# Late cross-attention of a two-layer decoder with column tiles over key chunks, and four changes of order

## Chip, cores and metric

The kernel runs on the 8 cores of one Trainium2 chip. Each core computes two of the 16 sequences by itself, with the same program; nothing is exchanged between cores. The metric is the device time of the slowest core in microseconds (us), as the median of several executions.

## The reference

The input x is 16 x 56 x 128, the context 16 x 1500 x 128. Two decoder layers follow one another, each of three blocks behind a layer normalisation, and each block is added to x:

```
x = x + self_attention(layernorm(x))         # 16 heads of 8 channels, rotary tables in layer 0, biases in layer 1
x = x + cross_attention(layernorm(x), ctx)   # layer 0: 16 heads of 64 with a score bias; layer 1: 16 heads of 8
x = x + feed_forward(layernorm(x))           # layer 0: experts choose their tokens; layer 1: 8 gated experts
```

The block that the change rewrites is the cross-attention of layer 1 ("late"). For each sequence and each head of 8 channels:

```
scores = einsum('bhqd,bhkd->bhqk', qh, kh) / sqrt(8)      # 56 queries x 1500 keys
weight = softmax(scores, axis=-1)
attn   = einsum('bhqk,bhkd->bhqd', weight, vh)
out    = concat(attn) @ W_o.T + b_o
```

## The kernel before

All eleven stages are written out by hand, engine by engine, with semaphores between them; order within an engine's program is the order of execution. The stages are: normalisation 0 and self-attention 0 (the opening), normalisation 1, cross-attention 0, normalisation 2, the sparse experts, normalisation 3, self-attention 1, normalisation 4, the late cross-attention, normalisation 5 and the dense experts. `B` is 2 (sequences of a core), `S` 56 queries, `S2` 1500 keys in `NC` = 12 chunks of `KC` = 125, or in `NKB` = 3 blocks of `KB` = 500.

**Late cross-attention.** The heads are taken in quads of four. A step `i` (0 to 7, `STEPS` = 8) is one sequence `i // 4` and one quad `i % 4`. The queries of a quad are spread over 4 x 56 = 224 columns (`QS`), each head in its own channels (`late_spread`, on VectorE for quad 0 and on GpSimd for the others, both sequences of a quad one after the other). A loop over `g` runs on TensorE, VectorE and ScalarE, six `g` to a step:

- `maxima(g)` (L914): one matmul of 112 query rows against 500 keys into one of three PSUM banks, and a VectorE `tensor_reduce` of that bank (L1127). After six of them `split_maxima` (L1135 to L1137) writes the negated row maxima as a high and a low part, and `turn_maxima` (L928) turns them into two rows of the query operand; ScalarE copies these in (`place_maxima`, L1087).
- `scores(k)` (L944), `LAG` = 10 behind: two key chunks of 125 keys as rows, 224 queries as columns, in two alternating banks; ScalarE takes the exponential of both chunks (`exps`, L1101) into `late_p[i]`.
- Sums of the exponentials: GpSimd adds chunks 0 to 6 (six additions a step, L1075), VectorE adds the others (L1161, 24 in all), and TensorE multiplies the partial sums by ones (`sum_up`, L951).
- `product(b, c)` (L968): four matmuls of 32 columns of weights each, side by side in the array, one for each quad, for one key chunk `c` of one sequence. It needs the exponentials of all four quads of that sequence, so seven `late_p` buffers are kept (two of them in the area of the expert weights) and all 12 products of a sequence stand behind its fourth step. Twelve of them, and 12 more for the second sequence, lie at g = 39 and later.
- `normalise(b)` divides on VectorE (L1142, L1143); `warm(n)` is n matmuls whose result nobody reads (L289); the output projection is L1032.

**Other places that the change touches.** At the start SyncE loads x, the identity, and the four projection matrices of self-attention 0 in one transfer (L1457, 256 KB); ScalarE's queue loads `cols` (biases), then two pieces of `consts` (L1519), of which the second (`HALF_MASK` on) is 41.5 KB. VectorE waits for both pieces and for `cols` before the keys of self-attention 0. It copies two bias columns over 112 columns each (`sa_bv`, `xa_bv`, L1566, L1567) in the opening. `norm_tensor(pe, 1, idle=(8, 4))` puts eight such idle matmuls ahead of the transpose of normalisation 1 (L302). `sparse_prepare` (L1192 to L1202) stands in VectorE's program between the last copies of cross-attention 0 and its addition to X (L825); GpSimd fills two rows of the late keys with ones at that time (`late_ones`, L1042) and then computes a low part of the late keys (L860). In self-attention 1 ScalarE loads the table of Sqrt (L393) and then copies value pieces 1 to 3 out of PSUM (L883); TensorE's value piece 3 (L876) waits for the copy of piece 1, and the output matmul (L363) stands behind piece 3. In normalisation 4 ScalarE copies the value pieces 4 and 5 ahead of the late queries (L1082). The weights of the dense experts come in four transfers of 1 MB, one after the sparse experts and three when the late buffers in their area are free.

## Time and profile before

| what | us |
|---|---|
| median of 3 runs (lowest to highest) | 230.0 (229.79 to 230.63) |
| the profiled execution's own time | 229.9 |
| its span on the slowest core (core 5); all cores | 228.1; 225.0 to 228.1 |
| TensorE busy, VectorE busy, ScalarE busy, GpSimd busy | 214.2, 151.4, 128.1, 87.5 |
| chain that ended last: TensorE, VectorE, ScalarE | 67%, 21%, 5% |

The span is from the first to the last instruction of one core. Times within it are from its start. Starts of matmuls are recorded and their ends are modelled, so the cost of one is read from the distance between starts.

### The profile page before, as it was taken

The page shows a single profiled execution, that of the slowest core. Times are in us where ns is not written, and L with a number is a line of the kernel's source. Part 1 is how long each engine was busy: PE and PEld are TensorE (multiplying, and loading weights), DVE is VectorE, ACT ScalarE, POOL GpSimd, SP SyncE. Part 2 cuts the span into 40 slices and gives each one's busy share as a digit, 9 for nine tenths or more (in the row PEclk, how much of TensorE's full clock was granted, in tenths as well). Part 3 has the DMA queues.
Part 4 walks back from the last instruction along what each step waited for, and adds up shares of the span by engine and source line. Part 5 has one row for each costly group of instructions (what it writes and reads, how often), then busy time and mean ns, then how long its engine had stood idle before and what let it go on. Part 6 is the DMA issues. An engine that isn't in the chain of part 4 may idle for free.

```text
span 228.1 us, 4435 instructions; the slowest of 8 cores (225.0 to 228.1 us)
## 1 busy us (share of the span) xinstructions
PE 214.2 (94%) x1657; PEld 172.0 (75%) x1657; DVE 151.4 (66%) x391; ACT 128.1 (56%) x262; POOL 87.5 (38%) x99
## 2 busy tenths in 40 slices
PE   8799999999999999989989987999999999999995
PEld 7398855888899888889766656867776666668994
DVE  2353588876799598567566455399999797644422
ACT  5157655666466475647357487705787254633853
POOL 1065399960000001600830651054888676620000
PEclk9889999999999999999999999999999799999999
DMA  6999832005991303000000499990000001950000
GB/s 127 273 287 232 271 127 113 0 0 78 333 341 36 35 2 46 0 3 0 1 3 0 92 217 218 212 255 7 3 0 0 3 0 34 310 214 0 0 4 10
DMA packets 5577, 22.18 MB, mean 97 GB/s; under 512 B 1626, under 2 KB 2106, under 8 KB 4276
## 3 DMA queue, kind: packets, MB, share of 16 engines
q1 hardware_dynamic: 5124, 21.80, 35.4%
q8 instruction: 13, 0.21, 0.4%
q10 hardware_dynamic: 432, 0.10, 0.2%
q14 instruction: 8, 0.07, 0.1%
HBM read 17.22 MB, written 0.06 MB: 76 GB/s over the span
## 4 chain that ended last, share of the span: by engine, by line
PE 67%; DVE 21%; ACT 5%; issue 3%; DMA 2%; SPq 0%; DVEq 0%; ACTq 0%
DVE ctxT L1127 8%; PE PS L560 8%; PE PS L583 5%; PE PS L549 4%; PE PS L289 4%; PE PS L968 4%; PE PS L585 4%; PE PS L584 4%; PE PS L551 4%; PE PS L550 4%; PE PS L1360 3%; PE PS L944 3%; PE PS L1369 3%; DMA proj<-in_proj 2%; PE PS L533 2%
## 5 line engine op out<-in xcount | busy, mean ns | idle before, releaser
L682 ACT ACTIVATE HL<-PS 125x512 fp32r<-125x512 f32 (+1 forms) x48 | 25.2, 543 | 28.0 <-PE PS L560 28.0
L759 DVE TENSOR_TENSOR HL<-PS,HL 125x512 fp32r<-125x512 f32 (+1 forms) x48 | 29.2, 622 | 10.8 <-ACT HL L682 8.2
L743 DVE CUSTOM_DVE_ANT_0 plain<-PS,plain,consts 128x500 f32<-128x500 f32 x42 | 30.8, 735 | 8.4 <-PE PS L551 7.9
L289 PEld LDWEIGHTS PS<-ones 128*128 128x128 f32 x190 | 28.2, 213 | 5.7 <-issue 3.4
L289 PE MATMUL PS<-ones 128*128 128x128 f32 x190 | 30.9, 302 | 1.4 <-DVE eps L1563 1.1
L1127 DVE TENSOR_REDUCE ctxT<-PS 112x1 f32<-112x500 f32 x48 | 30.1, 671 | 1.5 <-PE PS L914 1.3
L560 PEld LDWEIGHTS PS<-consts,plain 128*125 128x125 f32 x168 | 25.2, 186 | 2.7 <-ACT plain L693 0.3
L560 PE MATMUL PS<-consts,plain 128*125 128x128 f32 x168 | 26.0, 272 | 0.0
L1042 POOL MEMSET HL<- 2x6000 f32 x2 | 10.2, 5098 | 41.0 <-PE PS L551 41.0
L693 ACT ACTIVATE plain<-plain,sums 128x1500 f32<-128x1500 f32 x14 | 21.6, 1546 | 5.8 <-DVE sums L751 5.7
L1101 ACT ACTIVATE plain<-PS 125x448 f32<-125x448 f32 x36 | 18.4, 545 | 9.2 <-PE PS L944 8.5
L1075 POOL TENSOR_TENSOR ctxT<-ctxT,plain 125x224 f32<-125x224 f32 x30 | 21.8, 726 | 4.3
L944 PE MATMUL PS<-HL 98*125 98x256 f32 x96 | 21.4, 309 | 0.5 <-ACT plain L1101 0.2
L914 PE MATMUL PS<-HL 96*112 96x500 f32 x48 | 20.6, 431 | 0.7 <-DVE ctxT L1127 0.4
L944 PEld LDWEIGHTS PS<-HL 98*125 98x125 f32 x96 | 15.9, 192 | 7.0 <-issue 4.5
L583 PE MATMUL PS<-HL 125*128 125x512 f32 (+1 forms) x48 | 20.1, 418 | 0.7 <-DVE HL L759 0.6
L549 PE MATMUL PS<-HL 128*128 128x500 f32 x42 | 19.4, 461 | 0.8 <-DVE sums L743 0.5
L585 PE MATMUL PS<-HL 125*128 125x512 f32 (+1 forms) x48 | 17.6, 366 | 0.0
L584 PE MATMUL PS<-HL 125*128 125x512 f32 (+1 forms) x48 | 17.5, 365 | 0.0
L550 PE MATMUL PS<-HL 128*128 128x500 f32 x42 | 16.3, 389 | 0.0
L551 PE MATMUL PS<-HL 128*128 128x500 f32 x42 | 16.3, 388 | 0.0
L549 PEld LDWEIGHTS PS<-HL 128*128 128x128 f32 x42 | 7.9, 188 | 5.5 <-DVE sums L743 3.7
(224 smaller groups left out, 401.5 us busy)
## 6 DMA issues: line engine op xcount, KB each, us to landing
weights_area<-in_experts SPq DMA_DIRECT2D x8, 1024.0 KB, 12.0
HL<-HL SPq DMA_DIRECT2D x20, 187.5 KB, 3.9
ctxT<-in_ctx_T SPq DMA_DIRECT2D x2, 750.0 KB, 17.4
plain<-in_bias SPq DMA_DIRECT2D x2, 750.0 KB, 18.0
weights_area<-in_ctx_V SPq DMA_DIRECT2D x2, 750.0 KB
weights_area<-in_fold SPq DMA_DIRECT2D x1, 1024.0 KB, 8.4
vo_w<-in_vo SPq DMA_DIRECT2D x1, 1024.0 KB, 26.7
HL<-plain SPq DMA_DIRECT2D x4, 187.5 KB, 3.9
```

Of the source, the lines that this page charges most:

```text
L289: nc.tensor.matmul(PS[:, bank, 0:128], ones[:, :], ones[:, :], start=True, stop=True)
L549: nc.tensor.matmul(dst, q_hi, kH[b][:, c], start=True, stop=False)
L550: nc.tensor.matmul(dst, q_hi, kL[b][:, c], start=False, stop=False)
L551: nc.tensor.matmul(dst, q_lo, kH[b][:, c], start=False, stop=True).then_inc(m["scores"], 1)
L560: mm = nc.tensor.transpose(PS[0:KC, 2 + k % 3, j * 128:(j + 1) * 128], prob[GA * g + j][:, k * KC:(k + 1) * KC], ident)
L583: nc.tensor.matmul(dst, v_hi, p_hi, start=k == 0, stop=False)
L584: nc.tensor.matmul(dst, v_lo, p_hi, start=False, stop=False)
L585: nc.tensor.matmul(dst, v_hi, p_lo, start=False, stop=k == NC - 1).then_inc(m["pv"], 1)
L743: nc.vector.tensor_tensor_reduce(prob[s][:, j * KB:(j + 1) * KB], PS[:, at % 2, 0:KB], bias_tile[s // GA][j], head_scale[:, s:s + 1], LOWE ...
L759: nc.vector.tensor_tensor(pL[k % 3][:, 0:width(g)], PS[0:KC, 2 + k % 3, 0:width(g)], pH[k % 3][:, 0:width(g)].bitcast(fp32), ALU.subtract) ...
L944: mm = nc.tensor.matmul(PS[0:KC, SCORE_BANKS[k % 2], a * QCOLS:(a + 1) * QCOLS], late_k[b][:, j * S2 + c * KC:j * S2 + (c + 1) * KC], late ...
L1127: nc.vector.tensor_reduce(late_part[i % 2][:, u // NKB, u % NKB:u % NKB + 1], PS[0:2 * S, g % 3, 0:KB], AX, ALU.max).then_inc(m["mx"], 1)
```

## The change

In the late cross-attention a product is now one step (one sequence and quad) and four key chunks: the four column tiles of the array hold the 32 value columns of one quad for four different chunks, and three such groups of four, accumulated, cover the 12 chunks. The result is a partial product in each of four tiles; it is kept by ScalarE (`keep_products`), and at the end of a sequence TensorE adds the four tiles of each quad with a 0/1 matrix `combine` (`gather`). The sums of the exponentials go the same way (`sum_chunks`, `sum_last`, `keep_sums`, two VectorE copies at the end). The exponentials of a step are used up within two or three steps, so three `late_p` buffers do, none in the area of the expert weights, and the dense experts' weights are loaded at once. The maxima are reduced two banks at a time, with four banks. GpSimd now makes seven additions for each of steps 0 to 6, VectorE one; step 7 has none. `late_spread` is one sequence at a time. The warm matmuls before a turn and two at the end are gone.

The four changes of order: (1) the query and key matrices of self-attention 0 are loaded by ScalarE's queue ahead of all others, and `cols` last; (2) the copies of `sa_bv` and `xa_bv` go into `sparse_prepare`, where `combine` is made too, and normalisation 1 has 2 idle matmuls for 8; (3) value pieces 1 and 2 of self-attention 1 are copied before the table load; (4) the last value piece is copied by VectorE instead of ScalarE.

```diff
-        late_p = [PA.take(KC, NC * QS).rearrange("p (c q) -> p c q", c=NC) for i in range(SLOTS)]
+        late_p = [slots[i % P_SLOTS] for i in range(STEPS)]                      # P_SLOTS = 3
...
@@ late_tensor
-                if g >= 3:
-                    pe.wait_ge(m["mx"], g - 2)
-                nc.tensor.matmul(PS[0:2 * S, g % 3, 0:KB], ...
+                if g % 2 == 0 and g >= 4:
+                    pe.wait_ge(m["mx"], g // 2 - 1)
+                nc.tensor.matmul(PS[0:2 * S, g % 4, 0:KB], ...
-                if i >= 2:
-                    warm(2, TURN_BANK)
                 pe.wait_ge(m["nmsplit"], i + 1)
+                if i >= 3:
+                    pe.wait_ge(m["sum_kept"], i - 2)
+            def by_tiles(bank, at, weights, x, first, last):
+                for t in range(4):
+                    mm = nc.tensor.matmul(PS[32 * t:32 * t + 32, bank, at:at + QS], weights(t), x(t), start=first, stop=last)
+                return mm
+            def product(i, n):
+                if n == 0 and i:
+                    pe.wait_ge(m["pv_kept"], i)
+                pe.wait_ge(m["exp"], STEP * i + 2 * n + 2)
+                by_tiles(PV_BANK, 0, lambda t: late_v[i // 4][:, 4 * n + t, 32 * (i % 4):32 * (i % 4) + 32],
+                         lambda t: late_p[i][:, 4 * n + t, :], n == 0, n == 2).then_inc(m["pv"], 1)
+            def sum_chunks(i):
+                if i:
+                    pe.wait_ge(m["sum_kept"], i)
+                pe.wait_ge(m["nmrow"], min(i + 3, STEPS))
+                pe.wait_ge(m["added"], POOL_ADDS * (i + 1))
+                pe.wait_ge(m["added2"], i + 1)
+                x = (late_p[i][:, NC - 2, :], late_p[i][:, NC - 1, :], late_acc2[i % 3], late_acc[i % 3])
+                by_tiles(TURN_BANK, SUM_COLUMN, lambda t: ones[0:KC, 0:32], lambda t: x[t], True, True)...
+            def gather(bank, at, b, quads):
+                for j in quads:
+                    mm = nc.tensor.matmul(PS[32 * j:32 * j + 32, bank, at:at + QS], combine[:, :],
+                                          late_part_sums[4 * b + j][:, at:at + QS], start=True, stop=True)
+                q, v = (g - LAG) // STEP, (g - LAG) % STEP                       # in the loop over g, TURN = 3
+                if v == 2 and q >= 1:
+                    product(q - 1, 2)
+                    if q >= 2:
+                        sum_chunks(q - 2)
+                if v == 5 and 0 <= q < LAST:                                     # LAST = 7
+                    product(q, 0)
+                    product(q, 1)
+                if g == STEP * STEPS + TURN:
+                    ...
+                    gather(ALL_PV[0], 0, 0, range(4))
+                    gather(ALL_SUMS[0], QS, 0, range(4)).then_inc(m["all_sums"], 1)
+                if q == LAST and v == 3:
+                    product(LAST, 0)
+                    sum_last(0)
+                if q == LAST and v == 5:
+                    product(LAST, 1)
+                    sum_last(1)
+            sum_chunks(LAST - 1)
+            sum_last(2)
+            product(LAST, 2)
+            ...
+            gather(ALL_PV[1], 0, 1, range(3))
+            pe.wait_ge(m["norm"], 1)
+            gather(ALL_SUMS[1], QS, 1, range(3))
+            pe.wait_ge(m["sum_kept"], LAST + 1)
+            gather(ALL_SUMS[1], QS, 1, (3,)).then_inc(m["all_sums"], 1)
+            pe.wait_ge(m["pv_kept"], LAST + 1)
+            gather(ALL_PV[1], 0, 1, (3,)).then_inc(m["all_pv"], 1)
+            warm(8, 4)
@@ late_gpsimd
-                for c in range(1, ADDED):
+                for c in range(1, POOL_ADDS + 1):                                # POOL_ADDS = 7, steps 0 to 6
@@ late_scalar
+            def keep_products(i):
+                act.wait_ge(m["pv"], 3 * (i + 1))
+                nc.scalar.activation(late_part_sums[i][:, 0:QS], PS[:, PV_BANK, 0:QS], ACT.Copy)...
+            def keep_sums(i):
+                act.wait_ge(m["sum"], i + 1)
+                nc.scalar.activation(late_part_sums[i][:, QS:2 * QS], PS[:, TURN_BANK, SUM_COLUMN:SUM_COLUMN + QS], ...
+                if i >= P_SLOTS and at == 0:                                     # in exps
+                    act.wait_ge(m["pv"], 3 * (i - P_SLOTS + 1))
+                    act.wait_ge(m["sum"], i - P_SLOTS + 1)
+                if v == 3 and q >= 1:                                            # in the loop over g
+                    keep_products(q - 1)
+                    if q >= 2:
+                        keep_sums(q - 2)
@@ late_vector
+            def maxima(p):
+                i, at = p // NKB, 2 * (p % NKB)
+                dve.wait_ge(m["mxmm"], 2 * p + 2)
+                bank = 2 * (p % 2)
+                nc.vector.tensor_reduce(late_part[i % 2].rearrange("p s w -> p (s w)")[:, at:at + 2],
+                                        PS[0:2 * S, bank:bank + 2, 0:KB], AX, ALU.max).then_inc(m["mx"], 1)
@@ sparse_prepare
+            dve.wait_ge(ld_cols, 16)
+            nc.vector.tensor_copy(sa_bv, cols[:, C_BV:C_BV + 1].broadcast_to([128, T]))
+            nc.vector.tensor_copy(xa_bv, cols[:, C_XBV:C_XBV + 1].broadcast_to([128, T]))
             chain.link(dve, nc.vector.memset(gate_rows[:, 0:256], 2.0))
...
+            chain.link(dve, nc.vector.tensor_reduce(combine[:, :], ident.rearrange("p (t c) -> p c t", t=4), AX, ALU.add))
             chain.link(dve, nc.vector.tensor_reduce(slot_col, own_slot, AX, ALU.add))
@@ self_scalar
+            if l:
+                gap(1, 3)
             nc.scalar.preload_act_table(ACT.Sqrt)
-            gap(1, 4)
+            gap(3 if l else 1, 4)
@@ SyncE, ScalarE, TensorE programs
-            sp.dma_start(proj[:, 0:W_SA1], t["proj"][:, 0:W_SA1]).then_inc(ld_sa0, 16)
+            sp.dma_start(proj[:, 2 * D:W_SA1], t["proj"][:, 2 * D:W_SA1]).then_inc(ld_sa0, 16)
+            act.dma_start(proj[:, 0:2 * D], t["proj"][:, 0:2 * D]).then_inc(ld_qk0, 16)
+            act.dma_start(consts[:, ROPE_Q:ROPE_K], ...)
             nc.scalar.preload_act_table(ACT.Sqrt)
+            act.dma_start(consts[:, HALF_MASK:CONSTS], ...)
             act.dma_start(cols[:, :], t["cols"]).then_inc(ld_cols, 16)
-            norm_tensor(pe, 1, idle=(8, 4))
+            norm_tensor(pe, 1, idle=(2, 4))
-            norm_scalar(act, 4, ACT.Exp, values=(4, 5))
+            norm_scalar(act, 4, ACT.Exp, values=(4,))
+            late_values_vector(dve, 5)
```

## Rows read from the trace of the kernel before

**Rows 1.** Head of the page: span, instructions, spans of the cores.
```profile
span 228.1 us, 4435 instructions; the slowest of 8 cores (225.0 to 228.1 us)
```
**Rows 2.** Chain that ended last, core 5, opening: start, length, what.
```profile
1.63 5.17 DMA proj<-in_proj
...
19.58 1.98 PE PS L289 x16
```
**Rows 3.** The same view of core 0, opening.
```profile
1.68 6.23 DMA consts<-in_consts
```
**Rows 4.** Timeline, VectorE, normalisation 1: start, length, engine, line, operation [idle before].
```profile
20.00 0.35 DVE L268 TENSOR_SCALAR xhat<-X,stats 112x128 f32<-112x128 f32 x1
```
**Rows 5.** Timeline, VectorE, end of cross-attention 0.
```profile
113.76 1.11 DVE L1202 COPY vo_w<-consts 8x256 f32<-8x256 f32 x1
```
**Rows 6.** Timeline, GpSimd, the same stretch.
```profile
109.64 5.09 POOL L1042 MEMSET HL<- 2x6000 f32 x1
114.81 1.24 POOL L860 TENSOR_TENSOR HL<-plain,HL 128x500 fp32r<-128x500 f32 x1
```
**Rows 7.** Timeline, VectorE, late stage, its small operations.
```profile
162.40 0.52 DVE L1137 TENSOR_TENSOR ctxT<-ctxT 112x2 f32<-112x2 f32 x1
...
170.76 0.66 DVE L1136 CAST ctxT<-ctxT 112x2 fp32r<-112x2 f32 x1
```
**Rows 8.** Timeline, GpSimd, late stage.
```profile
166.07 0.67 POOL L1075 TENSOR_TENSOR ctxT<-plain 125x224 f32<-125x224 f32 x1
...
170.73 0.67 POOL L1075 TENSOR_TENSOR ctxT<-plain 125x224 f32<-125x224 f32 x1
```
**Rows 9.** Timeline, ScalarE, self-attention 1 and normalisation 4.
```profile
140.27 1.28 ACT L393 ACT_TABLE_LOAD   x1
141.57 1.09 ACT L883 ACTIVATE vo_w<-PS 125x512 f32<-125x512 f32 x2
...
146.38 1.09 ACT L883 ACTIVATE vo_w<-PS 125x512 f32<-125x512 f32 x2
```
**Rows 10.** Timeline, TensorE, self-attention 1.
```profile
142.22 1.14 PE L876 MATMUL PS<-proj,ctxT 128*125 128x128 f32 x8 [0.89 <-ACT vo_w L883]
```
**Rows 11.** Timeline, VectorE, start of the late stage.
```profile
147.73 0.33 DVE L1120 SCALAR_TENSOR_TENSOR ctxT<-PS,cols,ctxT 32x112 fp32r<-32x112 f32 x1 [1.41 <-ACT ctxT L1082]
...
153.97 3.60 DVE L1127 TENSOR_REDUCE ctxT<-PS 112x1 f32<-112x500 f32 x6
...
158.37 3.60 DVE L1127 TENSOR_REDUCE ctxT<-PS 112x1 f32<-112x500 f32 x6
```
**Rows 12.** Timeline, TensorE, late stage.
```profile
155.67 0.41 PE L944 MATMUL PS<-HL 98*125 98x256 f32 x2
...
182.57 0.40 PE L944 MATMUL PS<-HL 98*125 98x256 f32 x2
182.81 0.39 PE L914 MATMUL PS<-HL 96*112 96x500 f32 x1
...
186.54 0.55 PE L928 MATMUL PS<-consts,ctxT 112*2 112x112 f32 x4
...
190.76 0.72 PE L944 MATMUL PS<-HL 98*125 98x256 f32 x4
...
192.95 0.54 PE L928 MATMUL PS<-consts,ctxT 112*2 112x112 f32 x4
...
201.37 0.56 PE L951 MATMUL PS<-ctxT,ones 125*32 125x224 f32 x8
...
206.00 1.13 PE L1032 MATMUL PS<-late_wo,vo_w 128*112 128x128 f32 x8
```
**Rows 13.** Chain that ended last, core 5, late stage.
```profile
186.61 0.47 PE PS L928 x4
...
196.26 1.65 PE PS L968 x32
```
**Rows 14.** Busy time by stretch, core 5: us, PE, PEld, DVE, ACT, POOL, PEclk, DMA, GB/s.
```profile
176.00:190.00 14.00, 13.80 (x132) 9.48 (x135) 12.46 (x31) 6.40 (x13) 9.86 (x14) 0.88 0.01 1
```

More of the change, by code:

```diff
@@ L203, in decoder_kernel @@
         late_qHL = spare.take(3 * QUAD, 4 * T).rearrange("p (j t) -> p j t", j=4)
-        late_acc = [spare.take(KC, HQ).rearrange("p (j q) -> p j q", j=4) for b in range(B)]
+        late_acc, late_acc2 = ([spare.take(KC, QS) for i in range(3)] for n in range(2))
         late_inv = spare.take(128, QS)
-        late_acc2 = inv_area[0:KC, 0:HQ].rearrange("p (j q) -> p j q", j=4)
         late_part = [spare.take(2 * S, 2 * NKB).rearrange("p (s w) -> p s w", s=2) for i in range(2)]
@@ L235, in decoder_kernel @@
         names = ("kmm kfull klo vmm vev wo ones qp qhi qlo qset_dve qset_pool mxmm mx nmsplit nmtr nmrow "
-                 "sc exp pv added added2 sum norm out").split()
+                 "sc exp pv pv_kept sum sum_kept added added2 all_sums all_pv norm out").split()
         la = {n: sem(f"late_{n}") for n in names}
@@ L947, in scores @@
                 mm.then_inc(m["sc"], 1)
-            def sum_up(x, first, last):
-                for j in range(4):
-                    mm = nc.tensor.matmul(PS[32 * j:32 * j + 32, SUM_BANK, 0:QS], ones[0:KC, 0:32], x(j),
-                                          start=first, stop=last)
-                return mm
-            def product(b, c):
-                if c == 0:
-                    if b:
-                        pe.wait_ge(m["mx"], STEP * STEPS)
-                    else:
-                        pe.wait_ge(m["qlo"], 4)
-                        pe.wait_ge(m["vev"], 3 * B)
-                pe.wait_ge(m["exp"], STEP * (4 * b + 3) + c // 2 + 1)
-                for j in range(4):
-                    r = slice(32 * j, 32 * j + 32)
-                    mm = nc.tensor.matmul(PS[r, PV_BANKS[b], 0:QS], late_v[b][:, c, r],
-                                          late_p[4 * b + j][:, c, :], start=c == 0, stop=c == NC - 1)
-                mm.then_inc(m["pv"], 1)
```

207 lines of the change are left out of this document (93 added, 114 removed).

## The prediction

> **What bounds the kernel now.** I read the page's head, then the chain of waits from end to end, then the timelines of the engines around each of the five places that the diff touches, and last the same places on other cores.
>
> The span of the slowest core is 228.1 us [rows 1]; 229.9 - 228.1 = 1.8 us lie around it. The median of the runs shown (230.0) is 0.1 above this execution, so I work from 229.9 and add 0.1 at the end. The stretches from the end of the opening to cross-attention 0's last copy, the sparse experts, and all behind the late stage are not edited; they move as a whole.
>
> - Opening: the chain goes through the projection weights, 5.17 us from issue, landing at 6.80, and later through 1.98 us of idle matmuls ahead of a transpose [rows 2]. On core 0 the chain goes through the mask piece of `consts` instead, 6.23 us, landing at 7.91 [rows 3].
> - End of cross-attention 0: VectorE's last copy of `sparse_prepare` runs 113.76 to 114.87 [rows 5], and only then is X added to. VectorE is the bound there, not TensorE.
> - Self-attention 1: TensorE stands 0.89 us for a ScalarE copy that is behind a table load [rows 9, 10].
> - Late stage, 147.73 to 206.00 [rows 11, 12]. In its first half VectorE sets the pace: two steps' first maxima lie 158.37 - 153.97 = 4.40 us apart [rows 11]. In the second half TensorE does: from one turn to the next 192.95 - 186.54 = 6.41 us [rows 12], because the 24 products of both sequences lie there.
>
> **Opening: the query and key weights alone, on another queue.** The keys could start at about 5.2 us instead of 6.84. But VectorE waits for both pieces of `consts` before its first operation, and the mask piece is issued third on its queue, at 1.68 us, as before. It landed at 7.91 on core 0 [rows 3]. The same bytes go over the same engines, and 128 KB now stand ahead of it in its own queue. So the late one is now the mask piece, and I take 0.0. Ends: -1.4 if the piece comes early enough; +0.8 if the 128 KB delay it.
>
> **Normalisation 1: 2 idle matmuls for 8.** The eight end at 19.58 + 1.98 = 21.56 [rows 2], while xhat is ready at 20.00 + 0.35 = 20.35 [rows 4]. Two of them (0.5 us) end at 20.08, so the transpose starts on xhat, near 20.4, and normalised x lands 0.95 us sooner. The 32 query matmuls behind it need only this. I take -0.95; ends -1.2 and 0.
>
> **The copies of two bias columns and `combine` in `sparse_prepare`.** Here I look for what is late next. L1202 copies 256 elements in 1.11 us [rows 5] and ends at 114.87. GpSimd's memset ends at 109.64 + 5.09 = 114.73 [rows 6]. In the late stage the CAST from SBUF to SBUF of two elements takes 0.66 us and ends at 171.42; GpSimd's addition beside it ends at 170.73 + 0.67 = 171.40 [rows 7, 8]. So a VectorE copy from SBUF to SBUF waits until GpSimd's running instruction is over. In the changed kernel the first such copy is `sa_bv`, at 112.55 (before four operations that did not wait), not the last one. It will stand until 114.73, and everything else follows: about 0.15 for it, 0.15 for the second copy, then memset, scan, product, two reductions and the last copy at some 0.3 each. That is 114.73 + 2.1 = 116.8. GpSimd's next instruction is there from 114.81 to 116.05 [rows 6], and a two-input VectorE operation on SBUF took 0.52 us beside such a one [rows 7]; if either the second copy or the scan waits for it, the end is 117.7 to 118.0. I take 117.8 for 114.87: +2.9. Ends: +0.6, the two copies and the reduction at their own length if nothing waits; +3.2, both waits.
> The Trainium skill ("SBUF — State Buffer", section "Who interferes with whom") says that copy and cast can take the pair of ports that VectorE shares with GpSimd, whoever starts first keeps it for the whole instruction, and that an operation with two SBUF inputs contends only with a GpSimd instruction that reads SBUF. The trace agrees on the copies (1.11 and 0.66 us). By that rule alone the scan waits for L860 if the second copy slipped through, so both branches end near 117.8; by the copies' rows alone the lower branch (116.8) stays open.
>
> **Self-attention 1: two copies ahead of the table load.** The first copy starts at 140.27 instead of 141.57 [rows 9]. TensorE was free 0.89 us before 142.22 [rows 10] and starts piece 3 there, near 141.3, less a little as the copy (0.55 us) is done at 140.85. The output matmul behind it then waits for VectorE's division, done at 142.2, and ends near 142.7 instead of 143.8. I take -1.1; ends -0.9 and -1.2.
>
> **Normalisation 4: the last piece on VectorE.** The two copies take 1.09 us [rows 9] and the late queries stand behind them; one of them goes to VectorE, idle then. The first L1120 comes 0.45 earlier; ends 0 and -0.55.
>
> **The late stage, from L1120 on.** Before: 147.73 to the output projection at 206.00 [rows 11, 12]. 1.4 of that is a clock drop: granted clock 0.88 over 176 to 190, so 0.12 x 14 = 1.7 at most [rows 14]. I leave 1.4 in on both sides.
> - *To the first scores* (g = 10): 155.67 - 147.73 = 7.94 before. One spread fewer ahead of the maxima (0.35), a pair instead of two reductions (1.1 us for 2 x 0.6), but the first pair waits for two matmuls. 7.35: -0.6.
> - *g = 10 to 47*: 190.76 - 155.67 = 35.1 before, 33.7 without the drop. After: a score pair or a maximum costs 182.81 - 182.57 = 0.24 [rows 12], a turn 0.47, four column tiles 1.65 / 4 = 0.41 [rows 13]. A full step has 12 x 0.235 + 0.47 + 4 x 0.41 = 4.93 us. To this comes what the sum leaves out: draining the tiles before a full matmul, waits for an exponential. In the 6.41 us from turn to turn there are 9 x 0.235, one turn, 6 groups of tiles and two idle matmuls (0.5), 5.55; 0.8 are left over. With 0.7, a step costs 5.65. Steps 0 and 1 have fewer groups: 5.3 + 5.2 + 4 x 5.65 + 1.1 (two `g` more) = 34.2: +0.5. VectorE (three pairs of 1.1, the split, one addition: 4.2) and GpSimd (seven additions at (170.73 - 166.07) / 6 = 0.78, 5.4 a step [rows 8]) stay below TensorE. GpSimd starts after the first exponential, 8.5 after L1120, and its 49 additions end at 46.5; the sum that needs the last one is due at 50.8. So it is 4 us from being the bound.
> - *g = 48 to 57*: 201.37 - 190.76 = 10.6 before. After: 10 x 0.235 + 0.47 + 12 x 0.41 = 7.7, and 1.6 of leftover (before 1.8): 9.3: -1.3.
> - *To the output projection*: 206.00 - 201.37 = 4.63 before. After: three groups of tiles 1.3, the gathering of products and sums in four pieces 1.6, then the eight idle matmuls 1.98 and one bias matmul 0.22: 5.1: +0.5. The reciprocal and the division begin before the last piece and are hidden by the idle matmuls.
> Sum of the stage: -0.9. Its ends: with no leftover (4.93 a step, 8.0 for g = 48 to 57) -5.5; with 6.41 a step, the nearest whole step of the trace, +3.9.
> The weights of the dense experts move to a time when nobody waits for them, and were not waited for: 0.
>
> **Sum.** 229.9 + 0.0 - 0.95 + 2.9 - 1.1 - 0.45 - 0.9 = 229.4; with 0.1 for the median 229.5. What the change wins in four places it loses in one, and the late stage is mostly a move of TensorE's work from a late to an early time, with ten groups of tiles more.
>
> **Rivals.**
> 1. *The late stage gains much more.* For it: half of the leftover in rows 12 belongs to bursts of 8 to 16 tiles after which ScalarE is idle; spread out, they may cost nothing. Against it: each burst also drains the array, and there are more bursts. At 5.05 a step and 8.3 for g = 48 to 57: 0.6 x 6 + 1.0 = 4.6 less: 224.9.
> 2. *The copies don't wait for GpSimd.* For it: nothing but that L1202 is one instruction. Then +0.6 for +2.9: 227.2.
> 3. *Slower.* TensorE's step is bound by a ring through ScalarE: a step now has six exponentials, the maxima row and two kept pieces, and `scores(k)` waits for the exponential two before it. If a kept piece delays that one, TensorE stands in each half step. At 6.41 a step it is 0.76 x 5 = 3.8 more: 233.3. It decides from 6.0 a step on (231.3). For it: 6.41 was measured with as many groups of tiles as maxima. Against it: ScalarE's step sums to 4.2 us.
> 4. *The order changes do nothing*, as the mask piece and the idle matmuls only swap places with other waits: near 230.5.
>
> **How the numbers follow.** Forecast case 0.50, with its own range 227.5 to 231.5 (the sizes in normalisation 1 and the opening, and 5.4 to 5.9 a step); rival 1 0.20, rival 2 0.08, rival 3 0.17, rival 4 0.05. The range that leaves out 2 in 10 is 225.0 to 233.0. A difference under 0.5% (228.85 to 231.15) can't be told from none. Faster: rivals 1 and 2 whole and 0.17 of the forecast case, 0.45. Same: 0.27 of the forecast case and rival 4, 0.32. Slower: rival 3 and 0.06, 0.23.
>
> **What would show it.** In the profile after: the copy of `sa_bv` some 2 us long, ending with GpSimd's memset, and X added to about 5 us after the last copy out of PSUM, for 2.4 before; if that distance is under 3.2, rival 2. First VectorE operation of self-attention 0 released by `consts`. Transpose of normalisation 1 within 0.1 us of xhat. The distance of the turns in the late stage: 5.4 to 5.9; near 5.0 is rival 1, above 6.0 rival 3. If sums wait for GpSimd's additions, its 4 us of slack was wrong. A total under 225 or over 233 would make the prediction wrong.

## The result, and the profile after

The changed kernel takes 236.43 us (235.49 to 236.78, four runs), the kernel before 230.31 beside it (229.79 to 230.63, and one execution in a slower state at 243.38, which that median counts): a ratio of 1.0265, 95% interval 1.0236 to 1.0293. It is slower, and 3.4 us above the top of my range. The profiled execution has a span of 234.7 us where the kernel before had 228.1 [rows 1].

The page of the changed kernel, two lines of the busy shares in 40 slices (tenths):

```profile
POOL 1055599930000006203700732055888888600000
PEclk9999999999999999999977999999999999999999
```

Two things stand out. The granted clock of TensorE has a dip in slices 21 and 22 (117 to 129 us, behind cross-attention 0) that nothing in the edit list names. And GpSimd is at 80% and more in six slices in a row, in the late stage, which makes it a suspect.

**Where the time went, by stage.** Each normalisation has one `xhat` operation (L268), so the kernel has six marks of its own. The table has the median over the eight cores of the distance from one such operation's start to the next, worked out from 48 rows a kernel (one profiled execution each).

| distance of the `xhat` starts, us | before | after | difference |
|---|---|---|---|
| normalisation 0 to 1 (self-attention 0) | 15.36 | 14.87 | -0.5 |
| 1 to 2 (cross-attention 0) | 96.29 | 98.60 | +2.3 |
| 2 to 3 (sparse experts) | 15.00 | 16.05 | +1.05 |
| 3 to 4 (self-attention 1) | 13.99 | 12.98 | -1.0 |
| 4 to 5 (late cross-attention) | 61.91 | 65.93 | +4.0 |

So there are two losses, one of 3.4 us around the end of cross-attention 0 and one of 4.0 in the late stage; 1.5 us are won in two others. The -0.5 is not clear of the spread, as self-attention 0 takes 14.5 to 16.2 us by core before and 13.9 to 17.0 after. After the change the sparse experts take 15.7 to 17.3. The late stage before takes 63.3 on the two cores with the clock drop and 61.9 to 62.1 on the six others.

**The first loss.** Timeline of core 7, changed kernel: start, length, engine, line, operation, tiles, shapes, and in brackets the idle time before it with what ended it. These lines answer to [rows 5, 6].

```profile
107.12 5.09 POOL L1058 MEMSET HL<- 2x6000 f32 x1
109.96 2.33 DVE L1227 COPY bv_rep<-cols 128x112 f32<-128x112 f32 x1
110.08 2.27 DVE L1228 COPY bv_rep<-cols 128x112 f32<-128x112 f32 x1
112.30 1.24 POOL L860 TENSOR_TENSOR HL<-plain,HL 128x500 fp32r<-128x500 f32 x1
112.65 0.97 DVE L1231 TENSOR_TENSOR_SCAN vo_w<-ones 128x32 f32<-128x32 f32 x1
...
115.02 0.29 DVE L828 TENSOR_TENSOR X<-X,PS 112x128 f32<-112x128 f32 x1
116.41 0.35 DVE L268 TENSOR_SCALAR xhat<-X,stats 112x128 f32<-112x128 f32 x1
116.81 0.32 PE L302 MATMUL PS<-consts,xhat 112*128 112x112 f32 x1 [2.77 <-DVE xhat L268]
```

Both copies of 112 columns take 2.3 us and end within 0.15 us of GpSimd's memset (107.12 + 5.09 = 112.21). The scan then takes 0.97 and ends 0.08 after GpSimd's next instruction (112.30 + 1.24 = 113.54). From the last copy out of PSUM (110.04) to the addition to X it is 4.98 us, on all eight cores; before it was 2.35 or 2.36 on all. The last line has the second half of the loss: TensorE, whose ten idle matmuls were over at 114.04, stands for 2.77 us until `xhat` is there. Before, it had stood 0.15, as the first row below shows (core 7, kernel before). What follows is seen in the stretch behind (second row: stretch and its length, busy time and count of PE, PEld, DVE, ACT, POOL, then granted clock, DMA share, GB/s), core 7 of the changed kernel, and in the idle matmuls of that stretch (third row):

```profile
115.76 0.31 PE L302 MATMUL PS<-consts,xhat 112*128 112x112 f32 x1 [0.15 <-DVE xhat L268]
...
120.00:126.00 6.00, 5.84 (x47) 4.44 (x50) 3.80 (x20) 3.82 (x7) 0.11 (x1) 0.90 0.01 3
119.30 2.40 PE L289 MATMUL PS<-ones 128*128 128x128 f32 x12
```

Over 118 to 126 us the eight cores have a mean granted clock of 0.60 to 0.80, where it was 1.00 on all of them before: of its two levels, full and half speed, it is at the lower one for a part of the stretch. The idle matmuls of the third row take 0.20 us each here.

**The second loss.** Chain that ended last on core 7, changed kernel, one step of the late stage (start, length, what); it answers to [rows 13], and to the turns in [rows 12]:

```profile
181.61 0.55 ACT plain L1125
182.16 0.25 ACT plain L1111
182.41 0.26 ACT plain L1115
...
182.80 0.54 PE PS L935 x4
```

The turn of the maxima (L935) waits for `keep_sums` (L1115), which stands behind `keep_products` (L1111), which stands behind the exponential of the same unit (L1125). The same view repeats at 176.38 and 189.22: a turn every 6.42 us. The turn must wait, for it writes the PSUM bank from which the sums are copied. I call this a ring, as each engine's next piece hangs on the other's last one: TensorE's turn on ScalarE's copy, the copy on the exponential ahead of it, and that one on TensorE's scores. In the timeline each of these turns has 0.53 us of idle time ahead of it, ended by L1115 (rows of the same kind stand below, with the fewer additions).

GpSimd looks just as full. Timeline of GpSimd, core 7, one step's seven additions and the next one's first:

```profile
181.33 0.67 POOL L1091 TENSOR_TENSOR ctxT<-plain 125x224 f32<-125x224 f32 x1
182.14 5.28 POOL L1091 TENSOR_TENSOR ctxT<-ctxT,plain 125x224 f32<-125x224 f32 x6
187.38 0.66 POOL L1091 TENSOR_TENSOR ctxT<-plain 125x224 f32<-125x224 f32 x1
```

187.38 - 181.33 = 6.05 us for seven, with no wait, in steps of 6.42. From the profile alone three answers were possible for the late stage: the ring through ScalarE, GpSimd's additions, or TensorE's own work. The experiments had to tell them apart.

### The profile page after: what moved, and what is told of

Read it like the earlier page. It is cut to its first block, busy times and chain, and to the rows that moved or that the text cites. A ratio compares the mean times of both kernels' runs of the same rounds, so it can differ in the third digit from the quotient of the medians.

```text
span 234.7 us, 4478 instructions; the slowest of 8 cores (230.6 to 234.7 us)
## 1 busy us (share of the span) xinstructions
PE 216.9 (92%) x1681; PEld 171.2 (73%) x1681; DVE 148.7 (63%) x353; ACT 130.9 (56%) x275; POOL 91.4 (39%) x101
## 4 chain that ended last, share of the span: by engine, by line
PE 75%; DVE 10%; ACT 7%; DMA 3%; issue 2%; POOL 2%; ACTq 0%; DVEq 0%
PE PS L563 7%; PE PS L955 6%; PE PS L948 6%; PE PS L289 5%; PE PS L586 5%; PE PS L552 4%; PE PS L921 4%; PE PS L588 4%; PE PS L587 4%; PE PS L553 3%; PE PS L554 3%; PE PS L1396 3%; DMA consts<-in_consts 3%; PE PS L1405 3%; ACT plain L1125 2%
## 5 line engine op out<-in xcount | busy, mean ns | idle before, releaser
L1091 POOL TENSOR_TENSOR ctxT<-ctxT,plain 125x224 f32<-125x224 f32 x42 | 33.0, 786 | 6.0
L1125 ACT ACTIVATE plain<-PS 125x448 f32<-125x448 f32 x48 | 25.5, 546 | 17.5 <-PE PS L948 15.8
L1158 DVE TENSOR_REDUCE ctxT<-PS 112x2 f32<-112x1000 f32 x24 | 28.3, 1192 | 8.4 <-PE PS L921 8.4
L289 PEld LDWEIGHTS PS<-ones 128*128 128x128 f32 x150 | 25.0, 239 | 5.6 <-issue 3.7
L289 PE MATMUL PS<-ones 128*128 128x128 f32 x150 | 27.4, 330 | 1.1 <-DVE eps L1595 1.1
L948 PE MATMUL PS<-HL 98*125 98x256 f32 x96 | 20.5, 300 | 0.6 <-ACT plain L1125 0.6
L554 PE MATMUL PS<-HL 128*128 128x500 f32 x42 | 16.2, 387 | 0.0
L955 PE MATMUL PS<-plain,vo_w 125*32 125x224 f32 x192 | 12.6, 361 | 0.9 <-ACT plain L1111 0.9
## 6 DMA issues: line engine op xcount, KB each, us to landing
weights_area<-in_experts SPq DMA_DIRECT2D x8, 1024.0 KB, 12.8
```

The source lines that it names most:

```text
L289: nc.tensor.matmul(PS[:, bank, 0:128], ones[:, :], ones[:, :], start=True, stop=True)
L948: mm = nc.tensor.matmul(PS[0:KC, SCORE_BANKS[k % 2], a * QCOLS:(a + 1) * QCOLS], late_k[b][:, j * S2 + c * KC:j * S2 + (c + 1) * KC], late ...
L1091: nc.gpsimd.tensor_tensor(acc, p[:, 0, :] if c == 1 else acc, p[:, c, :], ALU.add)\
L1125: nc.scalar.activation(late_p[i][:, 2 * at:2 * at + 2, :], PS[0:KC, SCORE_BANKS[k % 2], :].rearrange("p (a q) -> p a q", a=2)[:, :, 0:QS], ...
L1158: nc.vector.tensor_reduce(late_part[i % 2].rearrange("p s w -> p (s w)")[:, at:at + 2], PS[0:2 * S, bank:bank + 2, 0:KB], AX, ALU.max).the ...
```

## The experiments

All ran beside the kernel before, in three groups of four; its medians there were 229.91, 229.95 and 229.84 us.

### The two bias copies back at an earlier place

```diff
         def sparse_prepare(dve, chain):
-            dve.wait_ge(ld_cols, 16)
-            nc.vector.tensor_copy(sa_bv, ...)
-            nc.vector.tensor_copy(xa_bv, ...)
         def cross_vector(dve, chain):
             m = xa0
+            dve.wait_ge(ld_cols, 16)
+            nc.vector.tensor_copy(sa_bv, ...)
+            nc.vector.tensor_copy(xa_bv, ...)
```

> The changed kernel, with the two copies of bias columns moved from sparse_prepare to the start of cross-attention 0 on VectorE, where it waits 1.9 us for ScalarE and GpSimd has nothing to do; the reduction into combine stays in sparse_prepare. Theory (a VectorE copy inside SBUF waits for GpSimd's memset, and all behind it comes late): the distance from the last copy out of PSUM to the addition to X falls from 5.0 us to 2.4 us as before, since the combine reduction lies under the wait that L1202 had anyway; TensorE's pause ahead of normalisation 2 goes, and with it the clock drop in the sparse experts (0.8 us). Together 3.4 us less: 233.0. Rival 1 (the loss is the length of the three added operations): only 0.4 us less, 236.0. Rival 2 (the clock drop has another cause): 2.6 less, 233.8, with the granted clock still low between 120 and 126 us.

Measured: 231.69 us (231.2 to 233.09), ratio 1.0073 (1.0042 to 1.0104). That is 4.7 less than the changed kernel, more than the 2.6 of the distance on VectorE. By the marks, the sparse experts go from 16.05 to 15.00, with a granted clock of 1.00 on all cores: the copies were also the cause of TensorE's pause and of the clock. Cross-attention 0 goes from 98.60 to 95.44. Of these 3.2 us, 2.6 are the distance on VectorE (4.98 and now 2.35 or 2.36 on every core), and 0.5 is the `xhat` operation of normalisation 1, which stood less long in this execution though no edit touches it (its waits are told with the term of normalisation 1 below). The other five kernels of this study that have the copies early show 15.00 in the sparse experts, the five others that have them late, with no more idle matmuls, 15.97 to 17.02.

### More idle matmuls over the pause

```diff
-            norm_tensor(pe, 2, (1, 2), idle=(5, 0))
+            norm_tensor(pe, 2, (1, 2), idle=(16, 0))
```

> The changed kernel with 16 idle matmuls instead of 5 ahead of normalisation 2, so that TensorE has no pause of 2.8 us there. Theory (the low granted clock in the gate of the sparse experts follows that pause): the clock stays at its upper level from 117 to 126 us and the stage from normalisation 2 to normalisation 3 falls from 15.8 to 15.0 us: 235.6. Rival (the clock drop does not hang on the pause): no change, 236.4, clock 0.5 to 0.9 as before.

Measured: 235.04 us (234.03 to 235.15), ratio 1.0212 (1.0152 to 1.0272), 1.4 less than the changed kernel. Core 7 of this kernel, timeline of TensorE around the transpose, and the same stretch of busy time as above:

```profile
113.54 3.73 PE L289 MATMUL PS<-ones 128*128 128x128 f32 x32
117.60 0.32 PE L302 MATMUL PS<-consts,xhat 112*128 112x112 f32 x1 [0.33 <-DVE xhat L268]
119.86 1.52 PE L289 MATMUL PS<-ones 128*128 128x128 f32 x12
...
120.00:126.00 6.00, 5.56 (x50) 4.09 (x52) 4.22 (x21) 4.59 (x8) 0.10 (x1) 1.00 0.00 0
```

The pause is 0.33 us for 2.77, the granted clock 1.00, and the twelve idle matmuls take 1.52 us for 2.40. The stage takes 15.00 us on each of the eight cores, for 15.7 to 17.3; cross-attention 0 keeps its length (98.39 for 98.60). The executions of the two kernels do not overlap (235.15 at most here, 235.49 at least there), though the intervals of their ratios do. So the loss splits: 2.6 us of standing copies and, by the median of the cores, 1.05 of clock behind the pause. The clock was lost because TensorE stood without work while VectorE was late: work over the pause alone brought it back.

### The orders alone

The four changes of order put on the kernel before; the late stage untouched (its diff is the part of the change outside the late functions).

> The kernel before with the four changes of order alone (without combine), its late stage untouched. Theory from the stages of the two profiles: opening and normalisation 1 give 0.3 to 1.2 us, the copies in sparse_prepare cost 2.6, the clock drop behind them 0.8, self-attention 1 gives 1.0, the last value piece on VectorE 0.5: 231.3 to 232.2, slower than before by 1.0 to 1.9. The rest of the 6.1 us, 4 to 5, is then the late stage. Rival (the late stage costs it all and the orders give what they were sized for): 227 to 228.5.

Measured: 231.46 us (230.43 to 233.35), ratio 1.0074 (1.0036 to 1.0113). Inside the expected span. The orders as a set cost 1.5 us, since one of them loses more than the others win; the other 5 us are mostly the late stage's, whose mark is 61.42 here and 65.93 in the changed kernel.

### The sums copied by VectorE

`keep_sums` goes from ScalarE to VectorE, behind the first pair of maxima of a later step.

```diff
-                    if q >= 2:
-                        keep_sums(q - 2)            # ScalarE
...
             for p in range(NKB * STEPS):
                 maxima(p)
+                if p % NKB == 0 and p >= 4 * NKB:
+                    keep_sums(p // NKB - 4)         # VectorE
```

> The changed kernel, with the copies of the quads' sums (keep_sums) taken by VectorE instead of ScalarE. Theory (ring through ScalarE: the turn of the maxima waits for keep_sums, which stands behind an exponential and keep_products, TensorE idle 0.5 us and 0.7 us late in each step from the third on): the distance of the turns falls from 6.42 us to 5.7, five steps of that 3.4 us less: 233.0. Rival 1 (TensorE's own work, with the draining between column tiles and full matmuls, fills the 6.42 us): turns stay 6.2 to 6.4 apart, 235.5 to 236.4. Rival 2 (GpSimd's seven additions a step set the pace): TensorE then waits for them in sum_chunks instead, turns 5.8 to 6.2 apart, 234 to 235.5.

Measured: 236.23 us (234.87 to 236.31), ratio 1.0248 (1.0191 to 1.0305): no gain. The number alone would have spoken against the ring. The trace does not; chain of core 7 of this kernel, one step:

```profile
183.78 0.43 PE PS L921
184.27 1.08 issue
185.35 0.39 DVE plain L1185
...
185.88 0.54 PE PS L935 x4
```

The turn now waits for VectorE's copy (L1185), which stands behind the 1.2 us reduction of the pair of maxima that TensorE has just delivered. I had taken one ring away and put in another of the same length: 6.65 us a step. GpSimd had time to spare here (three waits for ScalarE of 0.96 to 0.98 us between 165 and 200, core 7), and the step was no shorter, which is a first sign against GpSimd.

### ScalarE's two copies ahead of the exponential

```diff
+                q, v = (g - LAG) // STEP, (g - LAG) % STEP
+                if v == 3 and q >= 1:
+                    keep_products(q - 1)
+                    if q >= 2:
+                        keep_sums(q - 2)
                 if g >= LAG:
                     exps(g - LAG)
-                q, v = (g - LAG) // STEP, (g - LAG) % STEP
-                if v == 3 and q >= 1:
-                    keep_products(q - 1)
-                    if q >= 2:
-                        keep_sums(q - 2)
```

> The changed kernel, with ScalarE's two copies (products, then sums) issued ahead of the exponential of the same unit instead of behind it. Ring theory: in the changed kernel's step TensorE ends the sums' matmuls at 180.93, but the copies start only when the exponential of 181.61 to 182.16 is over, and the turn waits for them until 182.80; ScalarE had been idle for 0.99 us before that exponential. Ahead of it they end at about 181.5, TensorE goes on without the 0.83 us of idle, and a step takes 5.5 to 5.8 us instead of 6.42. Seven steps: 4.4 to 6 us less, 231 to 232. GpSimd theory (its seven additions a step, 6.09 us without a pause, set the pace): a step of 6.1 us or more, 234.5 to 236.4. TensorE's own work (5.2 us of matmuls with the turn) allows no less than 5.3.

Measured: 232.24 us (231.66 to 232.49), ratio 1.0105 (1.0076 to 1.0134), 4.2 less than the changed kernel, with two copies put ahead of one exponential and no work taken away. Timeline of ScalarE and TensorE, core 7 of this kernel:

```profile
183.47 0.36 ACT L1111 ACTIVATE plain<-PS 128x224 f32<-128x224 f32 x1
183.85 0.36 ACT L1115 ACTIVATE plain<-PS 128x224 f32<-128x224 f32 x1
184.46 1.02 ACT L1125 ACTIVATE plain<-PS 125x448 f32<-125x448 f32 x2 [0.26 <-PE PS L948]
185.06 0.55 PE L935 MATMUL PS<-consts,ctxT 112*2 112x112 f32 x4
```

The copies run in time in which ScalarE was idle before (0.99 us ahead of the exponential of 181.61 in the changed kernel), it even waits 0.26 for the next scores, and the turn has no wait. Turns lie 5.83 apart (179.23, 185.06, 190.88); the late stage takes 62.01 for 65.93. The ring theory holds, and GpSimd's pace did not set the step of 6.42: its additions are the same ones.

### Fewer additions on GpSimd, without and with the copies moved

```diff
-POOL_ADDS = 7
+POOL_ADDS = 3
...
+                by_tiles(TURN_BANK, SUM_COLUMN, lambda t: ones[0:KC, 0:32],
+                         lambda t: late_p[i][:, NC - 6 + t, :], True, False)
                 by_tiles(TURN_BANK, SUM_COLUMN, lambda t: ones[0:KC, 0:32], lambda t: x[t],
-                         True, True)
+                         False, True)
```

> The changed kernel with three of GpSimd's seven additions a step, the four chunks that are no longer added going to TensorE as four more matmuls in the column tiles (0.22 us a step). Ring theory: the step stays at 6.42 and gains the 0.22 of matmuls, which stand ahead of the exponential's scores in the ring: 6.6 us a step, 237 to 238. GpSimd theory: a step of 5.5 to 5.9, 231 to 233.

Measured: 239.38 us (237.75 to 239.79), ratio 1.0388 (1.0311 to 1.0464). GpSimd waits 4.5 or 4.6 us a step for the exponentials; a step takes 6.79 us:

```profile
179.59 0.54 PE L935 MATMUL PS<-consts,ctxT 112*2 112x112 f32 x4 [0.54 <-ACT plain L1117]
186.39 0.54 PE L935 MATMUL PS<-consts,ctxT 112*2 112x112 f32 x4 [0.52 <-ACT plain L1117]
```

The turn's wait is that of the changed kernel, and the four more matmuls add 0.37 a step in full (I had put 0.22, having taken the count of the row, x16, for the matmuls; each of the eight is recorded twice). GpSimd at over 80% busy was not the bound of the changed kernel's step.

> Both edits: ScalarE's two copies ahead of the exponential, and three additions on GpSimd instead of seven. Ring theory: as the copies alone plus 0.22 us of matmuls a step, 5.7 to 6.0, 232 to 233.5. If GpSimd is the next bound behind the ring: below the copies alone, 230 to 231.5, with the copies alone at 6.1 a step. GpSimd theory alone: as the fewer additions.

Measured: 235.28 us (234.86 to 235.76), ratio 1.0223 (1.0155 to 1.0291), a step of 6.20. That is above all my numbers: 3.0 more than with the copies moved alone, and 0.37 a step explain about 2.2 of it (the late stage takes 64.20 for 62.01); the other 0.8 I can't place. The direction is plain: with the ring gone TensorE itself is the bound of the step, and work given to it costs its full length. In the chain of core 7 a group of 12 matmuls takes 1.27 us where one of 8 takes 0.89.

### Both losses undone

> The changed kernel with ScalarE's copies ahead of the exponential and with VectorE's two value-bias copies back at the start of the encoder cross-attention. The gains should add: 236.4 less 4.7 (the two bias copies, as measured) less 4.4 to 6 (ring) gives 226 to 227.5, under both kernels. By the GpSimd theory 229.8 to 231.7.

Measured: 227.72 us (226.93 to 229.04, and once 250.31), ratio 0.9901 (0.9864 to 0.9937), less than both kernels. The two gains add: 236.4 - 4.7 - 4.2 = 227.5.

### One group of column tiles a step

In the kernel of the last section the chain of a step is TensorE alone, without one wait. Core 7:

```profile
180.05 0.43 PE PS L951 x2
180.48 0.89 PE PS L958 x16
181.37 0.41 PE PS L924
181.79 0.24 PE PS L951 x2
182.03 0.23 PE PS L924
...
182.72 0.44 PE PS L951 x2
183.17 0.90 PE PS L958 x16
184.06 0.41 PE PS L924
```

A maximum (L924) or a pair of score matmuls (L951) costs 0.23 or 0.24 us, but 0.41 to 0.44 where a group of column tiles (L958) stands next to it. I took both neighbours for edges of the group, 2 x 0.19. The rows bear out the one behind only. Below are the weight load of the pair at 182.72, in the timeline of the same core, and four rows of the chain of the kernel before, core 5:

```profile
182.66 0.29 PEld L951 LDWEIGHTS PS<-HL 98*125 98x125 f32 x2 [0.27 <-ACT plain L1128]
...
183.20 0.43 PE PS L944 x2
...
183.86 0.24 PE PS L944 x2
184.10 1.65 PE PS L968 x32
185.75 0.41 PE PS L914
```

The long pair ahead of a group is one whose weight load has just waited for an exponential; before, such a pair cost 0.43 with no group beside it, and a pair directly ahead of a group 0.24. What is a group's own is the 0.18 us behind it (0.41 for 0.23) and 0.13 inside: 8, 12 and 16 matmuls take 0.89, 1.27 and 1.65 us, which is 0.095 for each and 0.13 once. So an estimate from these rows is 0.31 us a group beside its matmuls. The Trainium skill ("TensorEngine Tiling (Array Packing)", section "Tiling Modes") says that changing the tiling mode, not just the tile, drains the engine; the trace agrees in the longer matmul behind each group. So I put the three groups of products and the sums of a step in one place:

```diff
                 if v == 2 and q >= 1:
-                    product(q - 1, 2)
+                    for n in range(3):
+                        product(q - 1, n)
...
-                if v == 5 and 0 <= q < LAST:
-                    product(q, 0)
-                    product(q, 1)
```

> The kernel with ScalarE's copies ahead of the exponential and the bias copies early (227.7), with one more edit: the three groups of products of a quad of heads stand together with its sums, 16 matmuls in column tiles once a step, instead of 8 at two places. In its trace TensorE works without a pause in each step of 5.83, and the full-array matmul on each side of a group takes 0.41 to 0.44 where it otherwise takes 0.23 or 0.24, with 0.89 for 8 matmuls in a group; the kernel before had 1.65 for 16. TensorE theory: one change of tile shape less a step, 0.4 us, and 0.13 of the group: a step of 5.3 to 5.5, seven steps 2.3 to 3.7, 224 to 225.5. If GpSimd is next (seven additions of 0.66 with 0.14 between them, 5.6, or 6.1 where an addition is stretched): a step of 5.6 to 5.8, 226 to 227.7. If the exponentials starve behind the longer block (1.65 us and two score banks): a step of 5.8 or more.

Measured: 227.16 us (226.5 to 227.83), ratio 0.9867 (0.9829 to 0.9906). A step is 5.55 us on all eight cores, 0.28 shorter where I had expected 0.33 to 0.53, and the late stage 60.78 for 62.00. The total fell by 0.6 only, and the intervals of this kernel and the last one overlap: the shorter step is shown, the shorter total isn't. Chain of core 2 of this kernel, and behind the dots a row of the timeline of TensorE at the end of its stage:

```profile
173.02 0.40 PE PS L951 x2
173.42 0.28 PE PS L924
173.70 0.24 PE PS L951 x2
173.94 1.65 PE PS L958 x32
175.59 0.41 PE PS L924
...
195.79 0.38 PE L958 MATMUL PS<-plain,ones 125*32 125x224 f32 x2 [0.57 <-POOL ctxT L1092]
```

One group is gone, which is worth 0.31 by the estimate above and 0.28 in the step: 16 matmuls take 1.65 (for 1.79 in two groups), and the 0.41 behind a group stands once. The long pair ahead of the second group is not gone: it has moved to an earlier place (0.40 at 173.02, and 0.28 behind it), where a weight load still waits for an exponential.

The last row shows what I had not looked for. Once on each core, at the end of the stage, a sum waits 0.54 to 0.58 us for GpSimd's last addition. On core 2 GpSimd works through its 49 additions from 152.93 to 195.50 without a wait, 5.45 to 7.08 us for seven, against a step of 5.55. In the two kernels with a step of 5.83 and seven additions that wait is 0.21 to 0.22 us, in the changed kernel there is none. So GpSimd, which did not bound the changed kernel, is close behind TensorE once the ring is gone.

### And one addition on VectorE

`POOL_ADDS` = 6, with a second VectorE addition into `late_acc2`.

> As the products in one group, and one of GpSimd's seven additions a step is done by VectorE (0.38 us). GpSimd next: the step falls by up to 0.8 against the one group alone, to 5.3. TensorE theory: no change against the one group alone, within 0.5 us.

Measured: 229.53 us (228.22 to 231.1, and once 250.77), ratio 0.9979 (0.9947 to 1.0011), 2.4 worse than the one group alone, where one theory had a gain and the other nothing. The step is 6.3 us. Chain of core 2 of this kernel:

```profile
171.98 1.20 DVE ctxT L1159
...
173.52 0.74 DVE ctxT L1190
174.26 1.12 DVE ctxT L1159
...
175.51 0.45 PE PS L924
```

VectorE is 86% busy over these steps (21.4 of 25 us), and in this part of the step two reductions of a pair (1.2 each) bound when TensorE may write the next bank, and an addition of 0.74 us put between them lengthens the step by about its own time. No sum waits for GpSimd any more, but that saves less than this costs. It is the same lesson as the ring, on another engine.

### The opening as before, and three orders alone

The kernel with one group, with the transfers and waits of the opening as in the kernel before:

> As the products in one group, with the opening's order of transfers and waits as in the kernel before. My prediction put the opening's new order at 0.0 (-1.4 to +0.8). In the changed kernel five of the eight cores show the last constants landing 4.5 to 6.8 us after issue, ahead of the first VectorE work, which the old order would have at 6.23 on core 0. If the order of the transfers costs: 0.5 to 1.5 us under the one group alone; if it is worth what it was meant to be: 0.5 to 1.4 over it; else within 0.5.

Measured: 227.03 us (226.31 to 227.33), ratio 0.9865 (0.983 to 0.99), against 227.16 with the new order. The order of the transfers shows no effect.

```diff
-            norm_tensor(pe, 1, idle=(8, 4))
+            norm_tensor(pe, 1, idle=(2, 4))
...
-            norm_scalar(act, 4, ACT.Exp, values=(4, 5))
+            norm_scalar(act, 4, ACT.Exp, values=(4,))
...
+            late_values_vector(dve, 5)
```

(and the gaps of self-attention 1), on the kernel before:

> The kernel before with three small edits alone: two idle matmuls instead of eight ahead of the first layer norm, the order in self-attention 1, and the last value piece on VectorE; neither the copies moved nor the transfers, nor the late stage. By the terms of the prediction -0.95 -1.1 -0.45: 227.5. From the order-only run (231.5) less the copies' 4.7: 226.8. If the three do nothing: 230.

Measured: 228.95 us (227.69 to 230.32), ratio 0.9948 (0.9914 to 0.9982): 0.9 us won, where my terms add up to 2.5. By the marks, self-attention 1 gives its 1.0, the late stage 0.5 (61.43 for 61.91) and cross-attention 0, behind the two idle matmuls, 0.94 (95.35 for 96.29). What is missing stands in the stage ahead of it, 16.19 for 15.36 in that execution, which the kernel with the old opening and one group doesn't show so (15.50); the cores of one execution differ by up to 3 us in that stage (14.4 to 17.4), and I leave open why.

## Why the prediction was wrong, step by step

I forecast 229.5; it was 236.4. Two steps failed. In the late stage I took a step to be set by TensorE's own work, 5.65 us, and it was 6.42, because the turn of the maxima waited for the sums that ScalarE keeps behind an exponential. And the term of the copies had nothing for TensorE's clock behind the pause that they cause, which cost about 1 us.

- **Opening, 0.0.** Held: the order of transfers gives 0.1 in the pair of runs made for it. The reason held too: on six of the eight cores the chain goes through the mask piece of `consts`; on core 0 it takes 6.77 us from issue, 6.23 before [rows 3].
- **Normalisation 1, -0.95.** A miss in size. The transpose does start on `xhat` now. But `xhat` itself is late on most cores:

```profile
17.65 1.01 POOL L637 TENSOR_TENSOR HL<-ctxT,ones 128x500 fp32r<-128x500 f32 x1
17.90 0.84 DVE L268 TENSOR_SCALAR xhat<-X,stats 112x128 f32<-112x128 f32 x1
18.80 0.32 PE L302 MATMUL PS<-consts,xhat 112*128 112x112 f32 x1 [0.68 <-DVE xhat L268]
```

  (timeline of core 7, changed kernel). It ends at 18.74 with GpSimd's instruction (17.65 + 1.01 = 18.66) and takes up to 1.37 us on other cores, where [rows 4] had 0.35. The kernel before had this wait too, 1.22 us on its core 0, but under the idle matmuls that I took away. I had read one core, one where it did not happen. From the start of `xhat` to the transpose it was 1.40 us on every core before; in the changed kernel it is 0.40 to 1.43, with a median of 1.02. So the term gave about 0.4, and its full size is its best case. The Trainium skill ("SBUF — State Buffer", section "Who interferes with whom") counts `tensor_scalar` among the operations that can take the ports shared with GpSimd; the trace agrees here. I had used that very rule on the copies and not on this operation.
- **The copies, +2.9.** The step itself held: +2.6 on the distance I had named, by the mechanism I had named, scan included; both copies were over 0.14 us after the memset, where I had put 0.15 for each. Undone, they gave 4.7. What the term lacked was its consequence on TensorE: a critical VectorE stretch that grows by 2.6 us is a pause of 2.77 us on TensorE, and the stage behind it ran at a lowered clock (1.05 us in the marks, 1.4 in the run with more idle matmuls). With 2.6 and 1.05, and 0.5 in normalisation 1 and 0.2 in self-attention 0 that differed from one profiled execution to the other, some 0.4 of the 4.7 are not accounted for.
- **Self-attention 1, -1.1.** Held: -1.0 in every kernel with the order.
- **Last value piece, -0.45.** Held: first L1150 comes 1.95 us after `xhat` on core 7; before, the same distance was 2.44 on core 7, so -0.49.
- **Late stage, -0.9.** The step that decided. By the marks the stage lost 4.0 with the 0.5 of the value piece already in it, so 4.5, where I had put a gain of 0.9. By my own four parts, on core 7 from its first L1150 at 147.13, it took 61.5 us for 58.3 on core 5 before, of which 1.4 was a clock drop that this core doesn't have: +4.6. The parts: to the first scores 7.9 for the predicted 7.35 (a miss of 0.5: GpSimd's spreads hold the maxima); g = 10 to 47 took 38.7 for 34.2; g = 48 to 57 10.1 for 9.3; to the output projection 4.8 for 5.1. Of the 4.5 in the second part, and 0.8 in the third, the ring made most: four distances of turns of 6.42, which are 5.83 without it (2.4), one of 6.20 for 5.15 (1.0), and 13.2 for 12.8 from the last turn to the output projection (0.4); 3.9 together in the marks. The rest is TensorE's own work: I had put 4.93 + 0.7 of leftover at 5.65, it was 5.83. By the rows of the last sections the leftover of 0.9 is 2 x 0.18 behind the two groups of tiles, 0.14 more inside them (1.79 for 1.65), and 2 x 0.2 in the two score pairs whose weight loads wait.

**The rivals.** Rival 3 was the one that came: a ring through ScalarE in which a kept piece delays TensorE, at 6.41 a step by its price and 6.42 in the trace. I gave it 0.17. Its place was off: not the scores waiting for a late exponential, but the turn waiting for the kept sums, which wait for the exponential. It alone would have given 233.3; the other 3 us are mostly the clock behind the copies (1.05), normalisation 1 (0.6 less won), the first part of the late stage (0.5) and TensorE's own step (0.18 in each). My argument against it, that ScalarE's step sums to 4.2 us, was true (ScalarE is 62% busy there) and did not matter. A share of busy time says nothing on a ring; the order of three instructions on the engine does. To find it I would have had to write down, for each PSUM bank that has a reader and a writer in the same step, the instruction ahead of the reader. The diff had one such pair that was new: `turn_maxima` waits for `sum_kept`, and `keep_sums` stands behind `exps` in `late_scalar`.

**GpSimd** was 4 us from being the bound, I wrote. In the changed kernel no sum waited for it, though it works through seven additions in 6.05 us where I had 5.4: one addition takes up to 1.80 us instead of 0.66. But that slack hung on the slow step. With the ring gone the last sum waits for it, 0.2 us at a step of 5.83 and 0.5 to 0.6 at 5.55.

## What to carry to other kernels

When an engine is moderately busy and another waits for it once in each step, look at the order of its instructions around that one, not at its load: here two copies put ahead of an exponential took 4.2 us off, while moving one of them to another engine took nothing, because there too it stood behind something long. When a critical stretch of one engine grows, ask what the others do meanwhile: TensorE without work for some 2.8 us cost 0.7 to 2.3 us more in the next stage, by core, and idle matmuls over the pause gave that back on all of them. And before cover such as idle matmuls is taken away, read what lies under it on all cores, not on the one whose chain is shown.

## What the hardware showed that I had not expected

- A group of column tiles among full-array matmuls costs TensorE 0.31 us beside its matmuls, an estimate from 0.18 in the matmul behind it (0.41 for 0.23) and 0.13 inside (0.89, 1.27 and 1.65 us for 8, 12 and 16); one group a step fewer gave 0.28. Four more matmuls in a group that is there anyway cost 0.37 (6.20 for 5.83 a step), no more than themselves.
- A pair of score matmuls whose weight load has waited for an exponential costs 0.43 or 0.44 us for 0.24.
- Two VectorE copies issued one behind the other during a GpSimd memset of 5.09 us both stood until its end, 2.33 and 2.27 us for 112 columns.
- `tensor_scalar` from SBUF to SBUF waits for a running GpSimd instruction as the copies do: 0.84 to 1.37 us for 0.35.
